# Layer one of a two-layer transformer kernel: a looped, phase-ordered schedule replaced by an unrolled one, with its elementwise work spread anew

### What is the reference?

```python
def _L0_attn_ref(X, W_in, b_in, W_out, b_out):
    QKV = jnp.einsum('bsd,ed->bse', X, W_in) + b_in
    Q, K, V = jnp.split(QKV, 3, axis=-1)
    Q, K = rope(Q, D // 2), rope(K, D // 2)        # interleaved pairs, first 128 of 256 features
    A = jnp.sum(feature_map(K) * V, axis=-2)       # feature_map: K / max(|K|, 1e-12)
    Y = jnp.einsum('bsd,ed->bse', A[:, None, :] * Q, W_out) + b_out
    return Y + X
...
x = L0_attn_X                                      # (4, 512, 256) float32
x = x + _layernorm(_L0_attn_ref(_layernorm(x), ...))      # layer one
x = x + _layernorm(_L0_ffn_ref(_layernorm(x), ...))       # causal attention, then an 8-expert top-2 MoE
return x                                           # _layernorm: (x - mean) / sqrt(var + 1e-5)
```

### Which lines change?

The loop is unrolled over the four sequences. All of x is loaded once, into a tile for four sequences, and is the residual too. xn, xnb, xnT, kv and qT become double-buffered, and tile-wise steps of one sequence are put between those of the other. The normalisations of x, of z and of zn (z normalised again) move to ScalarE as x times rstd plus an offset. bn_aggr replaces the small operations on the moments. The sum of squares of z is dropped: its root is taken from the variance of x1. The squares of K are taken before its rotation. The rotation of K moves to GpSimd, and W_out is scaled on ScalarE. y is written straight into the kept x1, whose mean term is left out and added in the combination as a shift per row (two more small operations for each sequence there). z is written straight to its place. PSUM banks for kv and q alternate in pairs, and the first K/V projection waits for all weights.

```diff
-        x = sb("x", [P, TS, D])
-        xres = sb("xres", [P, TS, D])
-        zc = sb("zc", [P, TS, D])
-        stats = sb("stats", [P, TS, 6])
-        mean = sb("mean", [P, TS])
-        apart = sb("apart", [P, TS])
-        spread = sb("spread", [P, TS])
-        rstd = sb("rstd", [P, TS])
-        xn = sb("xn", [P, TS, D])
-        xnb = sb("xnb", [P, TS, D])
-        xnT = sb("xnT", [P, DC, S])
-        kv = sb("kv", [P, TS, 2 * D])
-        kswap = sb("kswap", [P, TS, ROT])
+        x = sb("x", [P, B, TS, D])
+        xn = sb("xn", [P, 2, TS, D])
+        xnb = sb("xnb", [P, 2, TS, D])
+        xnT = sb("xnT", [P, 2, DC, S])
+        kv = sb("kv", [P, 2, TS, 2 * D])
+        kswap = sb("kswap", [P, 2, ROT])
+        kturned = sb("kturned", [P, 2, TS, ROT])
...
-        def over_sequences(eng, step):
-            step(None, 0)
-            with eng.Fori(0, B - 1) as b:
-                step(b, b + 1)
-            step(B - 1, None)
...
+            for b in range(1, B):
+                sp.dma_start(x[:, b], xd[b]).then_inc(x_loaded[b], 16)
...
+            def make_state(b):
+                pe.wait_ge(kvprod_ready, 2 * b + 2)
+                pe.wait_ge(rnorm_ready, b + 1)
+                if b:
+                    pe.wait_ge(y_taken, 2 * b)
+                for m in range(DC):
+                    for t in range(TS):
+                        last = pe.matmul(ps[:, STATE_BANK, m:m + 1], kvprod[:, t, m * P:(m + 1) * P], rnorm[:, b, t:t + 1],
+                                         start=(t == 0), stop=(t == TS - 1))
+                last.then_inc(state_in_psum, 1)
+            def make_y(b):
+                pe.wait_ge(wstate_ready, b + 1)
+                pe.wait_ge(q_turned, b + 1)
+                pe.wait_ge(q_taken, (b + 1) * (DC + 1))
...
+            def turn_zn(b):
+                pe.wait_ge(zn_ready, b + 1)
+                pe.wait_ge(xnT_ready, min(b + 3, B))
+                if b:
+                    pe.wait_ge(hT_done, b)
...
+            turn_xn(0)
+            pe.wait_ge(win_loaded, 16)
+            pe.wait_ge(weights_loaded, 16 * len(loads))
+            for b in range(B):
+                project_kv(b)
+                if b + 1 < B:
+                    turn_xn(b + 1)
+                project_q(b)
+                if b:
+                    turn_zn(b - 1)
+                make_state(b)
+                make_y(b)
+            turn_zn(B - 1)
...
+            def normalise_x(b):
+                act.wait_ge(x_scaled, b + 1)
+                if b >= 2:
+                    act.wait_ge(xnT_in_psum, b - 1)
+                    act.wait_ge(xnb_ready, b - 1)
+                for t in range(TS):
+                    last = act.activation(xn[:, b % 2, t, :], x[:, b, t, :], ACT.Identity, bias=offset["x"][:, b, t:t + 1],
+                                          scale=rstd["x"][:, b, t:t + 1])
+                last.then_inc(xn_ready, 1)
...
+            def deviation(n, b):
+                act.wait_ge(var_ready[n], b + 1)
+                if n == "x1":
+                    act.activation(root["zn"][:, b, :], moments[n][:, b, :, 1], ACT.Sqrt, bias=eps_square[:, 0:1], scale=1.0 + EPS)
+                act.activation(root[n][:, b, :], moments[n][:, b, :, 1], ACT.Sqrt, bias=keep["eps"][:, 0:1]).then_inc(root_ready[n], 1)
...
+            def scale_wout(b):
+                act.wait_ge(state_taken, b + 1)
+                for m in range(DC):
+                    last = act.activation(wstate[:, m, :], woutT[:, m, :], ACT.Copy, scale=state[:, b, m:m + 1])
+                last.then_inc(wstate_ready, 1)
...
+            for b in range(B):
+                square_k(b, 0)
+                if b:
+                    deviation("y", b - 1)
+                square_k(b, 1)
+                if b == 0:
+                    deviation("x", 1)
+                square_k(b, 2)
+                if b == 0:
+                    normalise_x(1)
+                else:
+                    deviation("x1", b - 1)
+                square_k(b, 3)
+                norm_k(b)
+                if b + 1 < B:
+                    take_xnT(b + 1)
+                take_q(b, 0)
+                if b + 2 < B:
+                    deviation("x", b + 2)
+                take_q(b, 1)
+                if b:
+                    make_zn(b - 1)
+                take_q(b, 2)
+                if b:
+                    high_hT(b - 1)
+                scale_wout(b)
+                if b:
+                    make_z(b - 1)
+                if b + 2 < B:
+                    normalise_x(b + 2)
+            deviation("y", B - 1)
+            deviation("x1", B - 1)
+            make_zn(B - 1)
+            make_z(B - 1)
+            high_hT(B - 1)
...
+            def turn_k(b, half):
+                at = slice(2 * half, 2 * half + 2)
+                pool.wait_ge(kv_taken, b * TS + 2 * half + 2)
+                if b >= 2:
+                    pool.wait_ge(kvprod_ready, 2 * (b - 1))
+                k = kv[:, b % 2, at, 0:ROT]
+                for s in range(2):
+                    pool.tensor_tensor(kswap[:, :, s:ROT:2], k[:, :, 1 - s:ROT:2], sin_tok[:, at, s:ROT:2], ALU.mult)
+                link(pool.tensor_tensor(kturned[:, b % 2, at, :], k, cos_tok[:, at, :], ALU.mult))
+                pool.tensor_tensor(kturned[:, b % 2, at, :], kturned[:, b % 2, at, :], kswap[:], ALU.add).then_inc(k_turned, 1)
...
+            add_outbias(0)
+            for b in range(B):
+                turn_k(b, 0)
+                turn_k(b, 1)
+                turn_q(b)
+                if b + 1 < B:
+                    add_outbias(b + 1)
...
+            def measure(n, b):
+                rows = x[:, b] if n == "x" else keep["x1"][:, b * TS:(b + 1) * TS, :]
+                if n == "x":
+                    dve.wait_ge(x_loaded[b], 16)
+                for t in range(TS):
+                    last = dve.bn_stats(stats[:, t, :], rows[:, t, :])
+                link(last)
+                for t in range(TS):
+                    last = dve.bn_aggr(moments[n][:, b, t, :], stats[:, t, :])
+                last.then_inc(var_ready[n], 1)
+            def against_mean(out, n, b, scale):
+                return dve.scalar_tensor_tensor(out[:, b, :], moments[n][:, b, :, 0], -1.0, scale[:, b, :], ALU.mult, ALU.mult)
...
+            def add_x(b):
+                dve.wait_ge(root_ready["y"], b + 1)
+                link(dve.reciprocal(rstd["y"][:, b, :], root["y"][:, b, :]))
+                against_mean(keep["shift"], "y", b, rstd["y"])
+                for t in range(TS):
+                    row = keep["x1"][:, b * TS + t, :]
+                    last = dve.scalar_tensor_tensor(row, row, rstd["y"][:, b, t:t + 1], x[:, b, t, :], ALU.mult, ALU.add)
+                link(last)
...
+            def scale_x1(b):
+                dve.wait_ge(root_ready["x1"], b + 1)
+                dve.reciprocal(zscale[:, b, :], root["zn"][:, b, :])
+                link(dve.reciprocal(rstd["x1"][:, b, :], root["x1"][:, b, :]))
+                against_mean(offset["x1"], "x1", b, rstd["x1"])
+                against_mean(offset["zn"], "x1", b, zscale).then_inc(x1_scaled, 1)
...
+            for b in range(B):
+                more = b + 1 < B
+                if b:
+                    low_hT(b - 1)
+                take_state(b)
+                take_y(b, 0)
+                take_y(b, 1)
+                if more:
+                    take_kv(b + 1, 0)
+                measure_y(b)
+                if more:
+                    take_kv(b + 1, 1)
+                add_x(b)
+                if more:
+                    take_kv(b + 1, 2)
+                measure("x1", b)
+                if more:
+                    take_kv(b + 1, 3)
+                scale_x1(b)
+                if more:
+                    multiply_kv(b + 1, 0)
+                    multiply_kv(b + 1, 1)
+                    invert_norm(b + 1)
+                if b == 0:
+                    measure("x", 3)
+                    scale_x(3)
+            low_hT(B - 1)
...
+                link(dve.scalar_tensor_tensor(offset[:, at], mean[:, at], -1.0, rstd[:, at], ALU.mult, ALU.mult))
+                link(dve.tensor_tensor(offset[:, at], offset[:, at], keep["shift"][:, b, :], ALU.add))
                 for t in tiles:
-                    last = dve.tensor_scalar(final[:, t, :], keep["z"][:, t, :], mean[:, t:t + 1], rstd[:, t:t + 1], ALU.subtract, ALU.mult)
+                    last = dve.tensor_scalar(final[:, t, :], keep["z"][:, t, :], rstd[:, t:t + 1], offset[:, t:t + 1], ALU.mult, ALU.add)
```

More of the change, by code:

```diff
@@ L84, in layer_one @@
         qsw = sb("qsw", [P, S])
-        qT = sb("qT", [P, DC, S])
-        state = sb("state", [P, DC])
+        qT = sb("qT", [P, 2, DC, S])
+        state = sb("state", [P, B, DC])
         wstate = sb("wstate", [P, DC, D])
[L88 to L93, removed]
-        zn = sb("zn", [P, TS, D])
-        zeros = sb("zeros", [P, 8 * D])
-        ps = ctx.enter_context(nc.psum_tensor("ps1", [P, 8, 512], F32))
```

(174 more changed lines are left out.)

283 lines of the change are left out of this document (85 added, 198 removed).

### Where does the old version spend its time?

How to read it: one execution, slowest core, us unless ns; L and a number is a source line. 1 busy time by engine, 2 the same in 40 slices (tenths; PEclk the granted TensorE clock), 3 DMA queues, 4 the chain that set the end, 5 groups by cost and what they waited for, 6 DMA issues and landing times. The chain is left out here.

```text
span 1509.2 us, 29286 instructions
## 1 busy us (share of the span) xinstructions
PE 1287.9 (85%) x8576; PEld 1067.4 (71%) x8576; DVE 844.2 (56%) x2281; ACT 808.7 (54%) x2096; POOL 627.5 (42%) x620
## 2 busy tenths in 40 slices
PE   4776499999999999999999997604999999999940
PEld 2443377777777777777777775504999999999940
DVE  3667255555555554555555552314776777777727
ACT  1222266666666666666666662304666666666610
POOL 2222577676676766767667661061000000000034
PEclk9788599999999999999999997556999999999975
DMA  8000211111111111110111100044566665666414
GB/s 273 28 28 14 99 35 51 36 35 49 35 42 37 33 49 35 42 44 26 49 41 36 35 23 21 6 164 164 198 219 205 215 206 195 210 207 203 152 57 123
DMA packets 119200, 140.42 MB, mean 93 GB/s; under 512 B 7553, under 2 KB 104577, under 8 KB 119169
## 3 DMA queue, kind: packets, MB, share of 16 engines
q1 hardware_dynamic: 116096, 131.65, 27.1%
q0 software_dynamic: 3072, 8.39, 1.7%
HBM read 121.40 MB, written 18.61 MB: 93 GB/s over the span
## 5 line engine op out<-in xcount | busy, mean ns | idle before, releaser
L903 DVE CUSTOM_DVE_ANT_0 ps<-ps,causal 128x256 f32<-128x256 f32 (+3 forms) x512 | 246.9, 510 | 217.8 <-PE ps L687 210.2
L774 ACT ACTIVATE probs<-ps,shift 128x256 f32<-128x256 f32 (+3 forms) x512 | 267.0, 529 | 132.7 <-DVE shift L903 125.7
L1301 PE MATMUL ps<-rowsT_high,w_high 128*128 128x256 f32 x736 | 211.1, 287 | 4.5 <-DVE w_low L1392 4.5
L1463 POOL DMA_INDIRECT y<-expert_rows,slots x32 | 31.2, 976 | 435.4 <-PEq L1434 426.0
L1301 PE MATMUL ps<-rowsT_high,w_low 128*128 128x256 f32 x736 | 209.2, 284 | 0.0
L1301 PE MATMUL ps<-rowsT_low,w_high 128*128 128x256 f32 x736 | 209.1, 284 | 0.0
L686 PE MATMUL ps<-k_high,q_parts 128*128 128x256 f32 (+3 forms) x512 | 181.8, 368 | 1.2 <-POOL q_parts L852 1.1
L709 PE MATMUL ps<-ident,probs 128*128 128x128 f32 x1280 | 181.3, 276 | 1.8 <-ACT probs L774 1.5
L1392 DVE TENSOR_TENSOR w_low<-w_raw,w_high 128x512 fp32r<-128x512 f32 x276 | 181.0, 686 | 0.0
L719 PE MATMUL ps<-probsT,v 128*64 128x256 f32 x1280 | 166.8, 389 | 1.3 <-ACT probsT L783 0.8
L709 PEld LDWEIGHTS ps<-ident,probs 128*128 128x128 f32 x1280 | 144.0, 140 | 27.8 <-issue 18.9
(11 more groups left out here) (188 smaller groups left out, 2692.1 us busy)
## 6 DMA issues: line engine op xcount, KB each, us to landing
w_raw<-in_w SPq DMA_DIRECT2D x69, 1024.0 KB, 5.0
scales<-row_scales SPq DMA_DIRECT2D x128, 128.0 KB, 3.2
wq_raw<-in_wq SPq DMA_DIRECT2D x32, 256.0 KB, 2.7
rows<-slot_rows SPq DMA_DIRECT2D x23, 256.0 KB, 4.9
expert_rows<-result SPq DMA_DIRECT2D x23, 256.0 KB, 4.9
slot_rows<-zeros SPq DMA_DIRECT2D x5, 1024.0 KB, 10.3
wkv_raw<-in_wkv SPq DMA_DIRECT2D x16, 256.0 KB, 2.7
x<-in_x SPq DMA_DIRECT2D x4, 512.0 KB, 4.7
```

The lines of the kernel that those rows point to most:

```text
L774: act.activation(probs[:, u % 2, h, 0:n], ps[:, SCORES + h, 0:n], ACT.Exp, bias=shift[:, u % 2, h:h + 1], scale=-1.0, accum_out=total[:, p ...
L903: dve.tensor_tensor_reduce(bank, bank, causal[:, S - n:S], -float(HD) ** -0.5, -NEG, ALU.add, ALU.min, shift[:, u % 2, h:h + 1]).then_inc( ...
L1301: last = pe.matmul(ps[:, UP + m % 4, at:at + BLK], parts[x][a][:, par, c, m * P:(m + 1) * P], rowsT[b][:, par, c * BLK:(c + 1) * BLK], sta ...
```

### What were the times without the change?

| what | value |
|---|---|
| median of 3 runs | 1511.97 us (1510.93 to 1512.13) |
| the profiled execution | 1510.98 us, span 1509.2 us |
| TensorE busy (matmul) | 1287.9 us, 85% of the span |
| VectorE, ScalarE, GpSimd busy | 844.2, 808.7 and 627.5 us |
| mean granted TensorE clock | 0.918 of full speed |
| layer one in the trace | start to 162.4 us (end of its last hT_low) |

### Faster or slower?

Run time went down by 1.2%.

The changed kernel took 1492.42 us (median of 4 runs, 1492.03 to 1493.29) beside 1511.45 us for the kernel before (1510.86 to 1512.13): the ratio is 0.9875, 95% interval 0.9858 to 0.9892. That is faster, as forecast, but 19 us were gained instead of 31.5, and the time lies 1.4 us above the range. The profiled execution has a span of 1490.5 us. Layer one ends at 145.06 instead of 162.41 us, 17.3 us earlier; the first gather of the combination starts 19.0 us earlier, so 1.7 us come from the stages between, which the change does not touch. They took 1291.9 us before and 1290.3 us after, and between 1290.1 and 1295.2 us in the other traces here, so 1.7 us is within their scatter. The last store is issued 18.4 us earlier, so the combination got 0.6 us longer.

What follows compares the result with a forecast made beforehand. The prediction took layer one's fixed alternation of VectorE and TensorE as the bound, then TensorE plus an unfillable bubble. Savings of 23, 6 and 4 us less 0.5 make 32.5 us; it predicted 1480 us, range 1472 to 1491.

Steps and rivals of the forecast that it cites:

- That the kernel gets faster: Whole kernel: predicted 1480 us against 1509.2, with chance 0.94 of being faster and 0.03 of staying within 0.2%.
- A step of 26.5 us, worth 23 us in three: Layer one's loop: each step falls from 34.2 to 26.5 us, saving 3 x 7.7 = 23 us.
- TensorE's 23.7 us plus 2.8 us that it can't fill: Loop step: the new limit is TensorE's work plus the bubble of state, copy, scaled W_out and y; step 26.5 us.
- A first y 6 us earlier: Start of layer one: first y ends near 38.5 instead of 44.4 us, as the next x no longer waits for its load.
- A tail 4 us shorter: End of layer one: the tail from the last y shrinks from 19.3 to about 15.5 us, worth 4 us.
- 0.5 us lost in the combination: Combination at the kernel's end: its two small operations cost 0.5 us.
- VectorE relieved to about 16 us, and that being a gain: Layer one: four normalisation passes and most small operations leave VectorE, whose work falls to about 16 us per sequence.
- ScalarE's busy time was to grow by 5 us: Layer one, per sequence: ScalarE gets some 5 us more work, at 404 ns a tile.
- GpSimd's was to reach 11 us: Layer one, per sequence: GpSimd trades copies for the rotation of K and reaches about 11 us.
- The rival of a TensorE at half clock throughout: Layer one: tile-by-tile order halves TensorE's clock, 23.7 us become 38, three steps 11 us longer, about 1524 us; slower 0.03.

### Why was the prediction wrong in size, though right in direction?

The forecast was 1480 us, with 1472 to 1491 as the range; 1492.4 us were measured, 19 us below the 1511.5 of before.

**The main cause of the measured gain** is work taken out of VectorE's serial chain by algebra, more than the new pipeline. The kernel before, its order kept, with only the small operations replaced by bn_aggr, y normalised and x added in one pass, and the squares of z dropped, ended layer one at 151.6 us instead of 162.4: 10.9 of the 17.3 us. This kernel took 1495.7 us, beside 1510.6 for the kernel before on the same chip. With only x loaded once layer one ended at 157.8 us, a gain of 4.6 us. Together these are 15.5 of 17.3 us, if the two add, which no run has tried. The changed kernel without its lead (the next x measured, normalised and transposed a step ahead) and with the three normalisations back on VectorE still ended layer one at 147.7 us, a gain of 14.7 us; the two gave the other 2.6 us. The algebra was measured in the old order only. The tile-wise order, the double buffers and the scaling of W_out on ScalarE were not tried by themselves.

**That the kernel gets faster** was right: layer one's chain was not set by a full engine, and that chain got shorter.

**The terms** of the forecast were 23 us in the three steps, 6 at the first y, 4 in the tail and 0.5 lost in the combination. Read at the ends of the y additions on VectorE, the first three were 10.8, 2.5 and 4.1 us, which make up the 17.3 us of layer one.

**A step of 26.5 us, worth 23 us in three** was the step that failed; measured were 10.8 us (98.4 to 87.6 us for the three). It failed in three places.
- 6.7 us: the first step took 33.2 us. It carries the moments of the fourth x at its end, and ScalarE, in strict order, had their root ahead of two things that TensorE needs. TensorE stood idle behind them for 4.58 us and then ran at a lower clock (0.74 over the step, 0.87 in the next). With that measurement moved into an idle stretch of VectorE the step took 27.0 us, layer one ended at 139.4 us and the kernel took 1485.0 us, inside the forecast range: the other misses alone would not have left it. The prediction took one step's length from the pattern of the steady steps, and never followed the extra work of the first.
- 4.2 us: 3 x 34.2 us was put down for the steps before, but the last of them, with no next sequence in it, took only 30.0 us. The baseline was mis-sized.
- 1.3 us: the steady steps took 27.2 and 27.1 us, so this term was nearly right, in part by luck. The forecast was TensorE's 23.7 us plus 2.8 us that it can't fill; without the stall TensorE is busy 22.5 of 27.0 us and idle 4.5, so one error offset the other. Of the idle time the wait for the scaled W_out (1.2 to 1.4 us) was named; the longest, up to 2.5 us for ScalarE's copy of q, was not.

**A first y 6 us earlier** was over-sized: the addition of the first y ended 2.5 us earlier (46.0 to 43.5). Removing the wait for x is worth 3.8 us, as x loaded once alone shows: the moments of the second x began 6.1 us earlier there, but then fell beside GpSimd's rotation of q, where three operations of 0.16 to 0.17 us took 1.19 to 1.23 each. The new order spends part of the 3.8 us: the first K/V projection starts at 15.28 us instead of 13.16, as it waits for all weights, and the transposes of the second x, put ahead of the q projection, make TensorE wait 2.16 us for ScalarE's pass. Without the lead the first y was added 1.1 us earlier (42.5).

**A tail 4 us shorter** was right: 18.0 to 14.0 us from the last y addition, and the algebra alone gave more (13.4 us). ScalarE's pass even costs 0.7 us here: with the normalisations on VectorE the tail is 13.3 us.

**0.5 us lost in the combination** was right: 0.6 us more between the first gather and the last store, of which 0.4 us are the two added operations (the last output pass starts 6.60 instead of 6.21 us after the last sum of expert rows begins).

**VectorE relieved to about 16 us, and that being a gain** was only partly right. It is busy 17.6 us in a steady step: its operations grow beside GpSimd, which got the rotation of K. The residual addition takes 2.94 us in the steps and 1.67 in the tail, where GpSimd is idle. Moved back to VectorE, the rotation cost layer one only 1.6 us. ScalarE's busy time was to grow by 5 us and grew by 2.9 and 2.1 in the steady steps (8.9 to 11.8 and 11.0); GpSimd's was to reach 11 us and took 12.2 and 9.5. The normalisations on ScalarE are worth 8.1 us of layer one with the lead of x in place and nothing stalling, 3.3 us without the lead; the lead is worth 5.0 us with them and 0.2 us without. Both together give 8.3 us, of which the stall took 5.7 back.

**The rival of a TensorE at half clock throughout** didn't come: the steady steps had 0.87 and 0.81. The low 0.74 of the first step went with its stall.

### What carries over to other kernels?

Follow an unrolled schedule step by step, the first and last iterations above all: on engines that run in strict order, one operation that is only prefetching for later stalls everything behind it if its input comes late. First shorten the serial chain by algebra; it paid 10.9 us here in the old order, while preparing the next x a step ahead and moving the normalisations to ScalarE paid 8.3 us at best and 2.6 us as built. Take the baseline of a sum over iterations from each iteration, not from the steady one times their number.

### What did the hardware show?

GpSimd can hold VectorE up for a whole instruction. A VectorE operation on 128 x 4 elements that takes 0.15 us alone took 1.24 us: it started at 91.86 us, inside a GpSimd multiplication that began at 91.61 us, and ended at 93.10, 0.04 us after it.

```profile
58.63 0.15 DVE L452 TENSOR_SCALAR knorm<-k_root 128x4 f32<-128x4 f32 x1
...
91.86 1.24 DVE L452 TENSOR_SCALAR knorm<-k_root 128x4 f32<-128x4 f32 x1
...
91.61 1.45 POOL L392 TENSOR_TENSOR qsw<-qsw,sin_ch 128x512 f32<-128x512 f32 x1
```

With x loaded once in the kernel before, three two-input operations on 128 x 4 elements each ended 0.02 us after one of GpSimd's (30.14 and 30.12, 31.37 and 31.35, 32.71 and 32.69 us). Four normalising operations of 0.35 us each took 3.37 us in all beside GpSimd's rotations of K and q. The Trainium skill, page "SBUF — State Buffer", section "SBUF: two separate sides", describes a port pair shared by the two as an exclusive lock, held for the whole instruction, while the other fully blocks; for VectorE operations with two inputs in SBUF (the three small ones, and the residual addition with 2.94 against 1.67 us) the traces agree. They also show that the loss is only as dear as its place. In the second step of the changed kernel it adds up to some 4.9 us (1.27 on the residual addition, 0.58 on two offsets, 1.95 on the four products of K and V, 1.09 on the norm of K), but with K rotated on VectorE again layer one ended 1.6 us later: the second half of that rotation then ran beside the turning of q, where a product of 0.42 us took 1.49.
